# One bank for a head's outputs in place of two, and a fourth slot for side products

## What was changed

There were eight banks: 0 to 2 for scores, 3 to 5 as side slots, 6 and 7 for a head's outputs in turn. Now 3 to 6 are side slots and every head's outputs are in bank 7, so the first weighing of a head waits for the evacuation of the head just before. The rows of the first modulation products move from bank 6 to bank 2. As each slot has semaphores, the two loads of the weight folds share theirs.

```diff
--- before.py
+++ after.py
@@ -90,7 +90,7 @@
 
 FIRST_PARTS, LATER_PARTS = (0, 1), (2, 5, 3, 4)
 PART_ROWS = 32
-PART_BANKS = (6, 7)
+PART_BANKS = (2, 7)
 BESIDE_MAXIMA = {("max", 0, 2 * k + 1): k for k in range(KT)}
 FIRST_TOP_UNIT = 6
 SHIFTS_STEP, SHIFTS_UNIT = 1, 4
@@ -365,8 +365,8 @@
     ident, had, mod, eps, scratch, su, sug = (K[n] for n in ("ident", "had", "mod", "eps", "scratch", "su", "sug"))
     T = dict(x=A["x"], st6=A["st6"], mv=A["mv"], rs=A["rs"], x_in=[sem(f"x_in{t}") for t in range(TT)],
              stats_ready=sem("stats_ready"), sd_ready=sem("sd_ready"), rs_ready=sem("rs_ready"), xn_ready=sem("xn_ready"), first_xn=sem("first_xn"))
-    SLOTS_SCORE, SLOTS_SIDE = 3, 3
-    score_bank, side, obank = banks[:, 0:3, :], banks[:, 3:6, :], banks[:, 6:8, :]
+    SLOTS_SCORE, SLOTS_SIDE = 3, 4
+    score_bank, side, obank = banks[:, 0:3, :], banks[:, 3:7, :], banks[:, 7, :]
 
     ow, kvw, mask, kvb, ob, kst, vs, ga = (A[n] for n in ("ow", "kvw", "mask", "kvb", "ob", "kst", "vs", "ga"))
     ht, pr, qw, qb, qs, qst, kv, m1, nm, mr = (A[n] for n in ("ht", "pr", "qw", "qb", "qs", "qst", "kv", "m1", "nm", "mr"))
@@ -419,7 +419,7 @@
     dve_step = sem("dve_step")
 
     small_in, had_ready = sem("ffn_small_in"), sem("had_ready")
-    across_in, raw_in, again_in = sem("across_in"), [sem(f"raw_in{n}") for n in range(FOLD_RING)], [sem(f"again_in{n}") for n in range(FOLD_RING)]
+    across_in, fold_in = sem("across_in"), [sem(f"fold_in{n}") for n in range(FOLD_RING)]
     fold_hi, fold_out = sem("fold_hi"), [sem(f"fold_out{n}") for n in range(2)]
     fx1_in, stats2_ready, sd2_ready, xn2_ready = sem("x1_in"), sem("stats2_ready"), sem("sd2_ready"), sem("xn2_ready")
     turned, h2_ready, crossed, hb_hi, hb_lo = sem("turned"), sem("h2_ready"), sem("crossed"), sem("hb_hi"), sem("hb_lo")
@@ -778,12 +778,12 @@
                 if kind == "across":
                     if i == 0:
                         act.dma_start(across[:], io["across"]).then_inc(across_in, 16)
-                    act.dma_start(raw[:, i % FOLD_RING, :], io["w_down"].rearrange("(q j) n -> j q n", j=FT)[i]).then_inc(raw_in[i % FOLD_RING], 16)
+                    act.dma_start(raw[:, i % FOLD_RING, :], io["w_down"].rearrange("(q j) n -> j q n", j=FT)[i]).then_inc(fold_in[i % FOLD_RING], 16)
                 else:
                     if i == 0:
                         for n in range(2):
                             act.wait_ge(fold_out[n], 16 * FT // 2)
-                    act.dma_start(again[:, i % FOLD_RING, :], across_rows[i * P:(i + 1) * P]).then_inc(again_in[i % FOLD_RING], 16)
+                    act.dma_start(again[:, i % FOLD_RING, :], across_rows[i * P:(i + 1) * P]).then_inc(fold_in[i % FOLD_RING], 16)
 
             def store_fold(key):
                 kind, i = key
@@ -982,7 +982,7 @@
                 act.wait_ge(pv_done, (H + 1) * PARTS_OF_HEAD)
                 if H >= 2:
                     act.wait_ge(gathered[H % 2], 80 * (H // 2))
-                nc.scalar.activation(oraw[:, H % 2, :], obank[:, H % 2, :], ACT.Copy).then_inc(o_copied, 1)
+                nc.scalar.activation(oraw[:, H % 2, :], obank, ACT.Copy).then_inc(o_copied, 1)
 
             def round_group(G, half):
                 act.wait_ge(group_scaled, 2 * G + half + 1)
@@ -1756,11 +1756,11 @@
                 kind, i = key
                 if kind == "across":
                     pe.wait_ge(across_in, 16)
-                    pe.wait_ge(raw_in[i % FOLD_RING], 16 * (i // FOLD_RING + 1))
+                    pe.wait_ge(fold_in[i % FOLD_RING], 16 * (i // FOLD_RING + 1))
                     r = side_slot(key)
                     last = nc.tensor.matmul(side[:, r, :], across[:], raw[:, i % FOLD_RING, :], start=True, stop=True)
                 else:
-                    pe.wait_ge(again_in[i % FOLD_RING], 16 * (i // FOLD_RING + 1))
+                    pe.wait_ge(fold_in[i % FOLD_RING], 16 * ((FT + i) // FOLD_RING + 1))
                     r = side_slot(key)
                     last = nc.tensor.matmul(side[:, r, :], had[:].bitcast(F32), again[:, i % FOLD_RING, :], start=True, stop=True)
                 last.then_inc(side_full[r], 1)
@@ -1891,7 +1891,7 @@
                     pe.wait_ge(y_ready, g + 1)
                     pe.wait_ge(d_in[g % D_RING], 16 * (g // D_RING + 1))
                     if g == 0:
-                        for r in (1, 2):
+                        for r in range(1, SLOTS_SIDE):
                             side_drained(pe, r)
                         pe.wait_ge(o_copied, ALL)
                     elif f == 0:
@@ -1963,8 +1963,8 @@
                     pe.wait_ge(exped, H * NU + FIRST_PART_UNITS)
                     if H % HEADS == 0:
                         side_taken(pe, ("v", b))
-                    if H >= 2:
-                        pe.wait_ge(o_copied, H - 1)
+                    if H:
+                        pe.wait_ge(o_copied, H)
                 else:
                     pe.wait_ge(masked, (H + 1) * len(TRIANGLES))
                     pe.wait_ge(summed, 2 * (H + 1))
@@ -1975,7 +1975,7 @@
                     else:
                         places, first, weights = [block(H, kt, qt) for qt in of], of[0] // PAIRS, vs[:, b % 2, kt, :]
                     moving = pr_blocks(places[0], places[-1] - places[0], len(places))
-                    out = obank[row * HD:(row + 1) * HD, H % 2, first * P:(first + len(places)) * P]
+                    out = obank[row * HD:(row + 1) * HD, first * P:(first + len(places)) * P]
                     last = nc.tensor.matmul(out.rearrange("p (a n) -> p a n", n=P), weights, moving, start=row not in begun, stop=part == 1 and last_of[row] == i)
                     begun.add(row)
                 last.then_inc(pv_done, 1)
```

## The computation

```python
mod = (_silu(c) @ wmod).reshape(4, 6, 1, -1)       # sa, ca, ga, sb, cb, gb
h = _layernorm(x) * (1 + ca) + sa
q = (h @ q_w.T + q_b).reshape(b, s, 16, 32)
k = h @ k_w.T + k_b
v = h @ v_w.T + v_b
scores = jnp.einsum('bqhd,bkd->bhqk', q, k) / 32 ** 0.5
attn = jax.nn.softmax(jnp.where(causal, -jnp.inf, scores))
x = x + ga * (jnp.einsum('bhqk,bkd->bqhd', attn, v).reshape(b, s, 512) @ o_w.T + o_b)
h = _layernorm(x) * (1 + cb) + sb
u = fwht(h * SU_ug) / 64
y = silu(u @ W_gate.T * (Wg * 64)) * (u @ W_up.T * (Wu * 64))
out = x + gb * ((fwht(y * SU_dp) / 64) @ W_down.T * (Wd * 64))
```

## Baseline

| | before |
|---|---|
| median of 3 runs | 1965.99 us (1965.46 to 1968.29) |
| the profiled execution, its own time | 1969.69 us |
| its span in the trace | 1967.7 us |
| TensorE matmul busy | 1893.2 us, 96% |
| TensorE weight load busy | 1575.5 us, 80% |
| VectorE busy | 1365.5 us, 69% |
| ScalarE busy | 858.1 us, 44% |
| GpSimd busy | 459.7 us, 23% |
| mean granted clock of TensorE | 0.989 |

### Profiler output for the unedited kernel

The page is one execution under the profiler, slowest core; times in us unless marked ns, Lnnn a source line. Parts: engine busy times, 40 slices in busy tenths (PEclk is TensorE's granted clock), DMA queues, the critical chain, the costliest instruction groups (busy, mean ns, idle before and its releaser), DMA issues.

```text
span 1967.7 us, 39650 instructions
## 1 busy us (share of the span) xinstructions
PE 1893.2 (96%) x15040; PEld 1575.5 (80%) x15040; DVE 1365.5 (69%) x3207; ACT 858.1 (44%) x1591; POOL 459.7 (23%) x525
## 2 busy tenths in 40 slices
PE   6999999999999999999999999999999999999998
PEld 3677777777777667667888789999999999999997
DVE  4788686778777666774557797676676776767755
ACT  4367555665556554562223442333323323333221
POOL 2345354535544354361000010010100100101000
PEclk8899999999999999999999999999999999999999
DMA  7432343324333456625448889788788797887884
GB/s 242 120 97 70 96 110 99 98 73 114 102 107 89 141 143 194 216 88 207 139 134 321 334 305 349 285 295 337 284 318 318 290 341 284 296 329 294 331 302 166
DMA packets 118708, 416.19 MB, mean 212 GB/s; under 512 B 26348, under 2 KB 39916, under 8 KB 104312
## 3 DMA queue, kind: packets, MB, share of 16 engines
q1 hardware_dynamic: 106856, 363.27, 54.4%
q10 hardware_dynamic: 11664, 50.40, 6.7%
HBM read 318.16 MB, written 61.10 MB: 193 GB/s over the span
## 4 chain that ended last, share of the span: by engine, by line
PE 47%; DVE 4%; ACT 2%; DMA 2%; issue 1%; SPq 0%; POOL 0%; DVEq 0%; ACTq 0%
PE banks L1811 22%; PE banks L1901 15%; PE banks L1681 8%; DMA upgate_items_dram<-items_ring 1%; PE banks L1777 1%; DVE ln_stats L1255 1%; PE banks L1771 1%; DVE x_normed L1267 0%; DVE y L1380 0%; DMA upgate_raw<-in_w_ug 0%; ACT silu_gate L914 0%; ACT y_split L899 0%; ACT L914 0%; ACT L920 0%; DVE out_sb L1452 0%
## 5 line engine op out<-in xcount | busy, mean ns | idle before, releaser
L1901 PE MATMUL banks<-d_ring,y_split 128*128 128x512 f32 x1536 | 377.5, 392 | 1.9 <-DVE y_split L1400 1.9
L1010 ACT ACTIVATE probs<-banks 128x512 f32<-128x512 f32 x576 | 314.4, 599 | 131.0 <-PE banks L1947 126.7
L1901 PEld LDWEIGHTS banks<-d_ring,y_split 128*128 128x128 f32 x1536 | 281.7, 188 | 56.9 <-DVE y_split L1400 2.1
L1811 PE MATMUL banks<-h_t_split,items_ring 128*128 128x256 f32 x2280 | 321.0, 283 | 1.9 <-DVE both L1357 1.9
L1811 PEld LDWEIGHTS banks<-h_t_split,items_ring 128*128 128x128 f32 x2280 | 299.0, 191 | 13.7 <-ACT h_t L825 4.0
L1735 PE MATMUL banks<-k_stack,q_stacks 96*128 96x512 f32 (+3 forms) x768 | 251.9, 372 | 21.3 <-DVE max_all L1169 7.9
L1947 PE MATMUL banks<-q_stacks,k_stack 98*128 98x512 f32 (+3 forms) x768 | 251.3, 369 | 4.4 <-DMA q_stacks<-neg_max_rows 3.6
L1811 PE MATMUL banks<-input_sums,items_ring 128*128 128x256 f32 x1710 | 236.2, 283 | 0.0
L1111 POOL TENSOR_TENSOR probs<-probs 128x1024 f32<-128x1024 f32 x64 | 153.4, 2398 | 327.1 <-ACT probs L1010 327.1
L1979 PE MATMUL banks<-probs,values 128*32 128x128 f32 (+1 forms) x3328 | 220.5, 320 | 3.1 <-POOL probs L1131 3.1
L1811 PEld LDWEIGHTS banks<-input_sums,items_ring 128*128 128x128 f32 x1710 | 218.9, 192 | 0.0
(11 more groups left out here) (180 smaller groups left out, 2711.5 us busy)
## 6 DMA issues: line engine op xcount, KB each, us to landing
items_ring<-upgate_items_dram SPq DMA_DIRECT2D x94, 1792.0 KB, 7.4
d_ring<-down_split_dram SPq DMA_DIRECT2D x128, 512.0 KB, 8.1
q_stacks<-q_split SPq DMA_DIRECT2D x192, 128.0 KB, 2.7
upgate_raw<-in_w_ug SPq DMA_DIRECT2D x32, 512.0 KB, 4.7
upgate_items_dram<-items_ring ACTq DMA_DIRECT2D x8, 1792.0 KB, 7.6
upgate_items_dram<-items_made ACTq DMA_DIRECT2D x8, 1792.0 KB, 6.8
x<-in_x SPq DMA_DIRECT2D x32, 256.0 KB, 3.0
o_group<-o_and_sums SPq DMA_DIRECT2D x256, 32.0 KB
```

The costliest lines, as they stand in the source:

```text
L1010: nc.scalar.activation(pr[:, probs_slot(H, u), :], score_bank[:, at % SLOTS_SCORE, :], ACT.Exp, scale=SCALE).then_inc(exped, 1)
L1811: last = nc.tensor.matmul(item_bank(g, item), weights[:, a, item, k * P:(k + 1) * P], by_key(item_input(blk, item, m))[:, k, :], start=(k ...
L1901: last = nc.tensor.matmul(acc[:, t, :], ys[s][:, a, t * P:(t + 1) * P], dr[g % D_RING][:, m, :], start=(f == 0 and a + m == 0), stop=(f == ...
```

## Timing with the edit

The kernel now needs 1.6% less time.

The changed kernel took 1935.88 us (median of 4, 1933.55 to 1937.2) against 1966.81 us for the kernel before (1965.46 to 1968.29) in the same comparison: ratio 0.9841, 95% interval 0.9824 to 0.9858, which is 31 us less.

A forecast was written before the change was run, and what follows sets the result against it. TensorE, with holes, was taken to bound the attention loop. Of 25 us of slot waits half to two thirds, 13 to 16, would be realised at no added cost: 1966 less 14 is 1952 us, range 1941 to 1963.

The forecast's parts named there:

- The cause: Attention loop: a side product waits for the readout four places before it, no longer three; faster by over 0.2% given 0.88.
- the sum of what the slot gives back: Attention loop: 25 us of matmul idle time behind side slots, half to two thirds realised, 13 to 16 us.
- little more: Weight loads in the attention loop: held up pipelined matmuls without showing as idle; a small extra gain, no number given.
- The cost side: A head's first weighing: needs the head before evacuated, costing nothing, as it already waits for exponential 5, behind that evacuation.
- The forecast's way to the other side: Evacuation of each head: comes late, 0.3 us in 64 heads, about 19 us, ending at 1971 us; slower given 0.04.
- given back: Attention loop: waits for masked probabilities (3.1 us before), exponentials and loads of the maxima come nearer; no size given.

## Review

### Why the prediction was wrong

**The cause was right.** The forecast was 1952 us, 14 less, and 1941 to 1963; measured were 1935.88, 31 less. The kernel became faster since TensorE no longer waits, before each side product, for the one three places before to be read out, but for the one four places before. With four slots in place but that wait put back for every product the kernel took 1970.61 us, 1.0004 of the kernel before; without it 0.9841. Within the interval of that ratio (0.9991 to 1.0018), that wait is the whole of the 31 us.

**The size was half of what was measured, and this put the time outside the range.** The step that failed is the sum of what the slot gives back: it took the 25 us that the matmuls sat idle behind slots, half to two thirds of it realised (12.5 to 16.7, taken as 13 to 16), and put only "a little more from weight loads that held up pipelined matmuls without showing as idle" beside it, which got no number in the sum. The first half of it held: the matmuls' idle time in the loop fell by 14.7 us, in the forecast 13 to 16. The "little more" was 15.7 us. That part is in the matmuls' busy time, 767.97 us before and 752.24 after, for 8112 matmuls in both. In a plain head without any idle time the same seven lines of the timeline took 1.72 us before and 1.37 after: a matmul is shown busy for 0.40 us, while the next started 0.23 us behind it where nothing held it, so a start that is late by less than the difference leaves no gap. With the old wait put back behind four slots the matmuls were busy for 766.19 us again, so this part too comes from the wait.

**The rows at hand showed that there was more, but not how much.** The matmuls' waits summed to 25 us. For the one line of maxima products, idle time with the weight loads' counted came to 69 us before and the prediction named it, then sized the sum by the matmuls alone. Over all side products the weight loads sat idle for about 80 us before (60 to 900 us; 54 until a slot's reader was done, 26 for no reason named), and for about 41 after. So the matmuls' sum was too small, and the weight loads' 80 us with the same half to two thirds would have forecast 40 to 54 us, too much: other waits took over a part, and of a late weight load not all is lost. In the plain head two of them were held for 0.53 us together, and the stretch came out 0.35 us shorter.

The Trainium skill (Perfetto Trace Analysis, Identifying the Most-Contended Engine) states that the matmuls' busy share is not a good measure of how near TensorE is to its limit, because matmuls are pipelined, and that the weight loads' busy share is one of the two to be used. This case's trace agrees: matmuls 95% busy in the loop before (767.97 of 804.60), weight loads 72%, and a queue one slot longer took 3.8% off.

**Waits that the profile did not name.** Part of the idle time of weight loads before was under "issue", where the profile shows nothing waited for. These are the weight loads' waits of the kernel before from 60 to 900 us, before transposed rows, transposed maxima, queries and projection, and folded weights:

```profile
PEld banks L1694 <- issue: 6.0, 24, 0.3
PEld banks L1742 <- issue: 5.8, 10, 0.6
PEld banks L1681 <- issue: 5.3, 19, 0.6
PEld banks L1765 <- issue: 5.0, 9, 1.1
...
PEld banks L1761 <- issue: 3.8, 14, 0.5
```

They sum to 25.9 us. After the change L1694 is no longer in that list, and the other four are 0.4, 3.0, 1.4 and 0.5 us, 5.3 in all. With the old wait put back behind four slots the same five sum to 25.7 us. All five are side products, so most of this part was a wait for a slot. The two largest rows under "issue", before the weighing (34.0 us) and the scores (22.8), take no side slot and hardly moved, to 31.4 and 21.9.

**The cost side was right.** A head's first weighing now waits for the copy of the head just before. With the single output bank and three slots the kernel took 1969.27 us, 1.0003 of the kernel before. ScalarE makes that copy before the exponential that the weighing waits for anyway, and in the changed kernel's trace no wait is put down to it. The forecast's way to the other side, 0.3 us in each of 64 heads, did not occur.

**Some was given back, but little where it was forecast.** The matmuls' waits for masked probabilities stayed at 3.1 us, those for exponentials went from 0.8 to 1.0 and for the loads of queries from 2.0 to 3.0. More was given back elsewhere: those for the negated maxima went from 0.4 to 2.9 us, and there are single stalls. Two heads took over 2 us more than before, while 57 of the 63 between the marks took at least 0.1 us less: head 35 10.3 and then 12.7 us, head 57 12.6 and then 14.7. TensorE waited up to 1.9 us for a load of queries in the first; in the second its weight load was held 1.9 us by the lower half of a folded tile, which stood behind ScalarE's 2.4 us for a store. Head 57 stalled longer, 17.4 us, in the kernel whose old wait was put back behind maxima alone. How much of these two stalls is owed to the longer queue is not shown: there is one trace of each kernel, and head 35 took 11.7 us in the one with a single output bank and three slots.

**What stays open.** How the 30.4 us split between waits behind maxima and behind the other readers: with the old wait behind maxima alone the loop took 30.9 us more than after the change, behind the others alone 13.8, more together than with the whole wait. Also open is how much of the 2.8 us ahead of the loop is owed to the slot. The granted clock there differs from one profiled execution to the next (from 40 to 60 us 0.75 before, 0.76 after, 0.62 to 0.74 in the kernels with the old wait behind some or all), and so does the time of the first copy, 81.6 to 87.4 us. In the loop itself the clock was 0.99 to 1.00 in all six kernels.

### What to carry to other kernels

Where TensorE's stream alternates with waits of some tenths of a microsecond, do not size them by the matmuls' idle time alone, which here showed 14.7 of 30.4 us. The weight loads' waits, with those called "issue" where the instruction needs a buffer, are nearer an upper bound: 80 us here. Between the two, compare the distance of starts in a repeat of the pattern with that of undisturbed ones. A second bank is worth its place only if some wait would otherwise end last: here an in-order engine did the copy before the work that the consumer awaited anyway, so the second output bank bought nothing, and as a fourth slot for readers that are late in bursts (VectorE's 0.64 us a bank against 0.47) it was worth 31 us.

### What the runs showed of the hardware that was not expected

Matmuls of 96 to 98 rows by 512 columns start 0.23 to 0.24 us apart when nothing holds them, and are shown 0.40 us long, or 0.50 where one starts late. Two partial waits can cost more together than the whole wait: with the old wait behind maxima alone the loop took 805.1 us, behind the others alone 788.0, behind all 804.5 and behind none 774.2. In the first of these TensorE sat idle 3.6 us in one head, at the end of a chain that began with ScalarE waiting 3.7 us for a store; with the whole wait ScalarE waited 1.6 us for it in the same head.
